# Five first-norm tiles with their squares on ScalarE, and SyncE's transfers in another order, in an eight-core RWKV and mixture-of-experts layer

### Which function is being tuned?

```python
k, v, r = x @ Wk.T, x @ Wv.T, sigmoid(x @ Wr.T)
state = decay * state + k * v          # along the tokens
x = layernorm(x + (r * wkv) @ Wo.T)    # first norm
w = softmax(x @ W_router.T + b_router) # only the top 2 of 8 are kept
x = layernorm(x + sum_e w_e * (x @ W_experts[e].T + b_experts[e]))   # second norm
```

### What was edited?

For tiles 8 to 12 VectorE's residual sum also gives the row sum, in the same instruction, and the two `bn_stats` and the aggregation are left out. ScalarE squares the deviations with a row sum before it normalizes. `norm(11)` goes behind `unit(NF + 14)` on VectorE. SyncE writes all rows of group B behind the last tile's normalization. At the end SyncE issues several loads ahead of stores, and four of the paired second norms come one or two expert tiles earlier on ScalarE. TensorE's order changes a little around the change of halves.

```diff
+SQ = range(8, 13)
-FINALS = {28: 0, 31: 2, 33: 4, 36: 6}
+FINALS = {27: 0, 29: 2, 32: 4, 34: 6}
...
-            unit(NF + 10, (1,))
+            unit(NF + 10, (1, 2))
             rank(0)
-            unit(NF + 10, (2,))
...
             otr(11)
+            omm(13)
             ort(11)
-            omm(13)
             otr(12)
             omm(14)
             ort(12)
+            omm(15)
             otr(13)
-            omm(15)
+            turn(0)
             ort(13)
-            turn(0)
             turn(1)
...
+                if i in SQ:
+                    v.scalar_tensor_tensor(out=y[:], in0=ps[:, :], scalar=1.0, in1=y[:], op0=ALU.mult, op1=ALU.add,
+                                           accum_out=mv1[:, 2 * i:2 * i + 1]).then_inc(y_done, 1)
+                    v.wait_ge(y_done, i + 1)
+                    ts(neg1[:, i:i + 1], mv1[:, 2 * i:2 * i + 1], -1.0 / D, ALU.mult).then_inc(ln_done, 1)
+                    return
                 tt(y[:], ps[:, :], y[:], ALU.add).then_inc(y_done, 1)
                 v.wait_ge(y_done, i + 1)
                 moments(y, i, mv1, neg1, ln_done)
...
             onehots(0)
+            unit(NF + 14)
             norm(11)
-            unit(NF + 14)
             unit(NF + 15)
...
                 step(s.activation(out=lnv[:, i:i + 1], in_=mv[:, 2 * i + 1:2 * i + 2], func=AF.Ln,
-                                  bias=eps[:, 0:1]))
+                                  scale=1.0 / D if mv is mv1 and i in SQ else 1.0, bias=eps[:, 0:1]))
...
             def apply(i):
                 s.wait_ge(ln_done, i + 1)
+                if i in SQ:
+                    step(s.activation(out=X1[:, i * 1024:(i + 1) * 1024], in_=xr[i % 3][:], func=AF.Square,
+                                      bias=neg1[:, i:i + 1], accum_out=mv1[:, 2 * i + 1:2 * i + 2]))
...
-                if i >= 3:
+                if 3 <= i < TA + 3:
                     keep(i - 3)
-            for i in range(13, TT):
-                sy.wait_ge(x1_done, i + 1)
+            sy.wait_ge(x1_done, TT)
+            for i in range(TA, TT):
                 keep(i)
...
-            for i in range(4):
+            for i in range(7):
                 load(i)
-            for i in range(4):
-                load(i + 4)
-                store(i)
+            store(0)
+            store(1)
+            load(7)
+            store(2)
+            store(3)
+            load(8)
             store(4)
             store(5)
-            for i in range(8, TC):
+            for i in range(9, 12):
                 load(i)
-                store(i - 2)
-            for i in range(TC - 2, TT):
+            store(6)
+            store(7)
+            load(12)
+            for i in range(8, TT):
                 store(i)
```

### What does the profiler show before the change?

The page is one execution under the profiler, slowest core; times in us unless marked ns, Lnnn a source line. Parts: engine busy times, 40 slices in busy tenths (PEclk is TensorE's granted clock), DMA queues, the critical chain, the costliest instruction groups (busy, mean ns, idle before and its releaser), DMA issues.

```text
span 480.0 us, 8979 instructions; the slowest of 8 cores (471.6 to 480.0 us)
## 1 busy us (share of the span) xinstructions
PE 425.0 (89%) x2543; PEld 219.6 (46%) x2543; DVE 273.1 (57%) x563; ACT 237.4 (49%) x378; POOL 143.9 (30%) x204
## 2 busy tenths in 40 slices
PE   8779999999999999988968699899999999989320
PEld 3235555555555555545534355444444455544100
DVE  0247767666767777687885327313313269833664
ACT  1225554455536667543535455343444446696226
POOL 8990000000510101112242134544344365442100
PEclk9889999999999999999989799999999999999655
DMA  7999999991399986549999622333333384584745
GB/s 99 163 153 169 164 161 154 190 170 32 44 191 213 258 197 121 119 110 193 191 175 194 196 76 104 124 125 124 103 118 110 107 266 158 191 300 154 240 169 220
DMA packets 32700, 76.13 MB, mean 159 GB/s; under 512 B 5510, under 2 KB 7558, under 8 KB 32656
## 3 DMA queue, kind: packets, MB, share of 16 engines
q0 software_dynamic: 23440, 47.76, 53.7%
q1 hardware_dynamic: 9216, 27.80, 16.8%
HBM read 85.80 MB, written 22.81 MB: 226 GB/s over the span
## 4 chain that ended last, share of the span: by engine, by line
PE 64%; DMA 11%; DVE 11%; issue 5%; ACT 4%; POOL 2%; another core or an unknown queue 1%; DVEq 0%; SPq 0%; ACTq 0%; POOLq 0%
PE psP L376 27%; PE pr L489 24%; PE psY L397 6%; DMA W<-xh 4%; DMA xg<-x_d,gi 4%; PE psX L462 3%; DMA mix<-y_d 1%; DVE st L675 1%; PE psT L410 1%; DVE bns L689 1%; DVE xr L656 1%; DMA gb<-y_d 1%; DVE bns L690 1%; PE psB L523 1%; ACT xsT L1065 1%
## 5 line engine op out<-in xcount | busy, mean ns | idle before, releaser
L376 PE MATMUL psP<-W 128*128 128x384 bf16 (+1 forms) x960 | 174.7, 343 | 9.7 <-DMA W<-xh 6.1
L489 PE MATMUL pr<-W,xsT 128*128 x624 | 144.4, 384 | 3.5 <-issue 2.2
L376 PEld LDWEIGHTS psP<-W 128*128 128x128 bf16 x960 | 93.8, 99 | 84.9 <-issue 16.9
L489 PEld LDWEIGHTS pr<-W,xsT 128*128 128x128 bf16 x624 | 59.6, 98 | 76.2 <-issue 14.3
L265 POOL DMA_DIRECT2D W<-we x64 | 34.3, 664 | 188.1 <-PE psP L376 187.9
L1071 ACT CAST yb<-pr 128x1024 bf16<-128x1024 f32 x39 | 39.4, 1010 | 76.7 <-PE pr L489 54.2
L292 POOL DMA_INDIRECT y_d<-yb,ri x39 | 41.0, 1052 | 84.7 <-ACT yb L1071 66.3
L1037 ACT ACTIVATE th<-psP 128x384 f32<-128x384 f32 (+1 forms) x40 | 20.4, 510 | 90.3 <-PE psP L376 90.3
L285 POOL DMA_INDIRECT xg<-x_d,gi x39 | 40.6, 1042 | 28.1 <-PE psX L462 14.3
L397 PE MATMUL psY<-wob,X 128*128 128x512 bf16 x208 | 47.3, 381 | 0.0
L1065 ACT COPY xsT<-psX 128x1024 bf16<-128x1024 bf16 x39 | 39.6, 1017 | 5.3 <-PE psX L462 4.1
(11 more groups left out here) (177 smaller groups left out, 374.7 us busy)
## 6 DMA issues: line engine op xcount, KB each, us to landing
W<-we POOLq DMA_DIRECT2D x64, 256.0 KB, 20.3
xr<-xt SPq DMA_DIRECT2D x16, 512.0 KB, 8.2
W<-wp POOLq DMA_DIRECT2D x24, 256.0 KB, 30.5
gb<-y_d SPq DMA_DIRECT2D x9, 512.0 KB
x_d<-X SPq DMA_DIRECT2D x16, 256.0 KB, 7.4
out<-z SPq DMA_DIRECT2D x7, 512.0 KB, 4.9
W<-xh POOLq DMA_DIRECT2D x16, 192.0 KB, 38.1
out<-X SPq DMA_DIRECT2D x6, 512.0 KB, 3.0
```

Of the source, the lines that this page charges most:

```text
L376: ins = t.matmul(psP[n % 4][:, 0:CHUNKS[c][1] * 128], wcol(ec, kind, dc), xcol(c, dc), start=(dc == 0), stop=(dc == DC - 1))
L489: ins = t.matmul(ps[:, h * 512:(h + 1) * 512], xsT[j % NX][:, dc * 128:(dc + 1) * 128], W[dc][:, bass.ds(col + 512 if h else col, 512)], s ...
```

### How long did it take before?

| what | value |
|---|---|
| time, median of 3 runs | 479.66 us (479.41 to 482.65) |
| the profiled execution's own time | 481.56 us |
| span of its slowest core (core 3) | 480.0 us |
| spans of the eight cores | 471.6 to 480.0 us |
| TensorE busy | 425.0 us (89%) |
| VectorE busy | 273.1 us (57%) |
| ScalarE busy | 237.4 us (49%) |
| DMA share, 252 to 264 us / 276 to 288 us | 1.06 / 0.24 |
| granted TensorE clock, 264 to 276 us | 0.73 of full speed |

### What was expected?

The prediction took two places on the chain that ends last as the bound, the change of halves and VectorE's load waits at the end: 479.7 - 4 - 10 = 465.7 us, range 460 to 473.

### Faster or slower?

Faster: a run takes 3.0% less time than it did.

The changed kernel takes 466.42 us in the median against 479.7 us before on the same chip: a ratio of 0.9701, with a 95% interval of 0.965 to 0.9752. A median counts every execution, while a ratio, and the single times given beside a median, leave out executions in which some cores ran longer at a lower clock (here one of 500.91 us; the other three took 465.10, 466.27 and 466.57 us).

The account below looks back on a forecast made before the run.

Parts of the forecast that it names:

- first term: At the change of halves, ahead of the expert tiles: waits removed there were to save 4 us of the kernel's time.
- What bounds the end, loads held behind stores: At the end VectorE idles 5.67 and 5.57 us for loads that sit on SyncE behind stores waiting for ScalarE.
- The size of the end, 10 us: At the end, loads issued early remove VectorE's 11.2 us of waits; 10 us counted because TensorE's last sums come close.
- TensorE's last sums as the new limit at the end: TensorE's last sums end at 458.5 us, just ahead of where VectorE would then need them, about 457 to 460 us.
- The 4 us at the change of halves: Ahead of the expert tiles: moving norm 11 removes TensorE's 2.54 us wait, late row writes relieve the gather; together 4 us.
- That what is saved there survives to the end: Between the change of halves and the end TensorE works without large gaps, so the 4 us saved should survive.
- The gather as the bound: The first gather, 17.65 us on saturated DMA engines, holds the first expert tile to 271.48 us; late row writes relieve it.
- The squares on ScalarE: In the changed norms, squares put about 1.2 us per tile on ScalarE, which has room.
- The strongest way to the other side: Late row writes and earlier loads crowd gathers and scatters, delaying the last scatter: about 486 us; slower by over 1%: 0.02.

### Why the sum was right and its first term wrong

The forecast was 479.7 us less 4 us at the change of halves and less 10 us at the end, 465.7 us; the kernel took 466.42 us. The main cause of the measured outcome is that SyncE's loads of the expert rows no longer stand behind stores that wait for ScalarE. With SyncE's new order at the end put alone into the kernel before, it took 465.8 us, a ratio of 0.9707 (0.9544 to 0.987), where the whole change has 0.9701 (0.965 to 0.9752). With everything but the end changed, the ratio was 0.9992 (0.9945 to 1.004).

- **What bounds the end, loads held behind stores: right.** Before, VectorE idled ahead of combines 9 and 11 (6.4 and 5.9 us in the mean of the cores), because loads 9 and 11 each went out 0.4 us (core 3) behind a store (of tiles 6 and 8) that had waited for ScalarE's paired norm. In the changed kernel the two waits are 1.4 us together. With only loads 9 to 12 moved, the kernel took 469.0 and 469.2 us, and both waits were gone.
- **The size of the end, 10 us: too small.** I counted 10 us, for two waits of core 3; the order alone gave about 14 us (0.0293 times 479.7). The forecast left out the waits ahead of combines 5, 7 and 8. All of them together fell from 20.1 to 4.6 us in the mean, 15.5 us. What is left is mostly the wait ahead of combine 8 (2.6 us in the mean), whose load waits for the scatters of the first 33 expert tiles (SyncE waited for them up to 6.1 to 8.6 us at a time, by core).
- **TensorE's last sums as the new limit at the end: right on five cores.** They end at 452.9 us in the mean, as before (452.3). Before, no core's VectorE waited for them. After, five of eight do, core 2 the longest (5.47 us, below). So combine 12 starts 15.3 us earlier, but the spans end only 13.4 us earlier. The slowest core (core 0) is not one of the five: its chain runs over load 9, 11.93 us from issue to landing, and then over VectorE's combines back to back.

```profile
445.02 0.15 DVE L652 TENSOR_SCALAR neg<-mv 128x1 f32<-128x1 f32 x1
450.65 0.70 DVE L689 BATCH_NORM_STATS2 bns<-pr 128x6 f32<-128x512 f32 x1 [5.47 <-PE pr L550]
```

- **The 4 us at the change of halves: wrong.** I took TensorE's idle time of 2.54 us before the last projection unit as removed, and the first gather, 17.65 us long, as what held the expert tiles. That idle time was removed, but one of 4.24 us came up (core 0) ahead of tile 12's transpose. ScalarE did tile 11's normalization ahead of the last unit's gate (its sigmoid of `r`), VectorE waited 3.05 us for that gate, and tile 12's residual sum stood behind it. With the gate moved ahead of that normalization the idle time was 2.30 and 1.31 us in two pieces (core 0), TensorE went from tile 12's output product to tile 15's in 15.6 instead of 18.3 us (mean of the cores), and the first expert tile started at 264.6 instead of 266.9 us.
- **That what is saved there survives to the end: wrong.** In the changed kernel the first expert tile started 1.3 us earlier than before in the mean, but the last one no earlier at all (its last matmul at 435.5 against 434.9 us). From the one to the other it took 168.6 us instead of 166.8 us. By core it was 164.2 to 170.0 us before and 167.2 to 169.7 us after, and why it grew stays open.
- **The gather as the bound: a reading of one core.** The chain ran over the first gather on six of the eight cores, but a long piece of a chain is not a wait of that length: on core 3, the slowest, TensorE waited 3.4 us for the gathers, on the other seven 0 to 2.0 us. Core 3's late start (271.5 us against 264.4 to 269.0 us elsewhere) could not be booked for the kernel. Writing group B's rows late, which should have freed the DMA engines, changed nothing that shows: with the rows written early again the kernel took 466.2 us against 466.4 us.
- **The squares on ScalarE: room, but no speed.** A tile takes 5.58 us from the start of its residual sum to the end of its normalization, with the squares on ScalarE (238.05 to 243.63 us) as with the statistics on VectorE (238.58 to 244.16 us in the kernel before). VectorE is free 1.3 us sooner, after 1.93 instead of 3.27 us, which the first half of the change did not turn into time (ratio 0.9992).
- **The strongest way to the other side, late writes and early loads that crowd the gathers and scatters (486 us), did not come.** From 200 us on, TensorE's waits for gathers on core 0 are one of 1.6 us, and the late rows cost nothing that shows.

So 465.7 us forecast and 466.42 us measured agree by luck: two errors cancel, 4 us that did not come, and some 4 us of the end that were not counted.

The Trainium skill, page "DMA: Bandwidth & Descriptors", section "Anatomy of one DMA — SWDGE (gpsimd) path", says that the DMA engines do not wait on semaphores, and that a wait happens on the issuing sequencer before dispatch. The trace agrees: in the kernel before (core 3) load 11 went out 0.4 us behind the store ahead of it (451.65 against 451.23 us) although the combine whose buffer it refills had ended its reads at 436.5 us, 15 us earlier.

### What carries over to other kernels?

When one queue issues both loads and stores, read in its timeline what each load goes out right behind: a load that goes out less than a microsecond behind a store, long after its own buffer came free, waits for the store's producer, and here moving such loads ahead was worth about 14 of 480 us. The Trainium skill, page "Perfetto Trace Analysis", section "DMA Optimizations", offers another way, one engine for inputs and another for outputs; no run here tried it. Before a wait is booked as saved, follow what the same engine meets next, read a wait of the slowest core on the other cores too, and look at the matmuls behind TensorE's idle time as well as at the idle time itself.

### What did the runs show that was not expected?

- Taking the statistics by a sum inside the add and squares on ScalarE is no shorter in latency than `bn_stats`: 5.58 us each way. Of it, reading the accumulators takes 0.08 us on VectorE and 0.19 us on ScalarE, beside 1.22 us for the sum and 1.15 us for the squares.
- TensorE's idle time of 4.2 us also costs behind its end. On core 3 of the changed kernel the output product behind it takes 5.57 us, and the next one, with as many matmuls, 3.61 us:

```profile
250.09 5.57 PE L398 MATMUL pr<-wob,X 128*128 128x512 bf16 x16
...
255.70 3.61 PE L398 MATMUL pr<-wob,X 128*128 128x512 bf16 x16
```

Over the eight cores that product takes 4.4 to 6.0 us. On core 0 the granted clock is 1.00 from 240 to 252 us, the 2.4 GHz level, and 0.72 of full speed from 252 to 258 us, so part of that stretch ran at the 1.2 GHz level. With the idle time in two pieces of 2.30 and 1.31 us (core 0, the gate ahead of tile 11's normalization) the granted clock was 1.00 from 252 to 258 us on all eight cores (on six of them from 240 to 252 us too), and 2.3 of the 2.7 us that this gained up to tile 15's product lie behind the idle time and not in it. The kernel before shows a drop too, around its idle time of 2.54 us on core 3: 0.79 from 240 to 248 us, 1.00 from 248 to 264 us.
- Eight writes of 256 KB issued within 4.5 us at the start of the expert tiles cost nothing that shows (466.4 us, against 466.2 us with each tile's rows written as soon as it was normalized).
